# Expert tiles of the second layer read from two tables, nine full tiles ahead of the last rows, with a new order of the stage before and drains on GpSimd

### Which function is being tuned?

```python
x = x + _L0_conv_ref(_ln_c(x), ...)              # linear attention
t = t + _L0_ffn_ref(_ln_t(t), Wg, W1, W2)        # 8 experts, top 2
x = x + _L1_conv_ref(_ln_c(x), kernel, bias)     # 3x3, 8 groups
t = t + _L1_ffn_ref(_ln_t(t), Ws, bs, W1, b1, W2, b2)

# _L1_ffn_ref
probs = softmax(xt @ Ws + bs)
prob_max, routes = max(probs), argmax(probs)
y[e] = gelu(xt @ W1[e] + b1[e]) @ W2[e] + b2[e]
out = y[routes] * prob_max
```

### Which lines change?

Two tables replace one. After the second unit is placed, `early_tiles` counts the full tiles of 128 rows that each expert has in the first 16 columns and lists the first nine of them; `late_tiles`, which VectorE runs behind the output of tile 0 of the mixture, lists the rest. SyncE loads the first nine tiles once 16 columns are scattered, issues all eight fills itself after the eighth load, and waits for the other scatters, the fills and the second table before the tenth. The order of several steps of the convolution stage changes on PE, VectorE and ScalarE, PE gets 20 products whose result nobody reads (`keep_busy`), GpSimd two drains, and the second layer's loop has two peeled rounds instead of one.

```diff
+EARLY_UNITS = 2
+EARLY_COLUMNS = UNIT[EARLY_UNITS - 1][1]
+EARLY = -(-(EARLY_COLUMNS * P - E * (P - 1)) // P)
...
-            peeled = 2 - l
+            peeled = 2
@@ SyncE
-                for e in range(E // 2):
+                for e in range(E):
                     sp.reg_load(fills[e], fill_at[0:1, e:e + 1])
...
                 def step(part, t):
+                    if isinstance(t.j, int) and t.j == UNROLL[1]:
+                        fill_regions()
+                    if isinstance(t.j, int) and t.j == EARLY:
+                        sp.wait_ge(exp_tab_ready, 3)
+                        sp.wait_ge(void_filled, 16 * (E + 1))
+                        sp.wait_ge(row_scattered[1], 16 * (ALL - EARLY_COLUMNS))
                     t.wait(sp, ym_ready, UNROLL[1])
                     sp.reg_load(at_row[t.u], row_tab[0:1, bass.ds(t.j, 1)])
                     if isinstance(t.j, int) and t.j == 0:
-                        sp.wait_ge(void_filled, 16 * (E + 1))
-                        sp.wait_ge(row_scattered, 16 * ALL)
+                        sp.wait_ge(row_scattered[0], 16 * EARLY_COLUMNS)
...
             load_experts(1, W1b, W2b)
-            fill_regions()
             load_rows()
@@ GpSimd
-                        bounds_check=E * CAP - 1, oob_is_err=False).then_inc(row_scattered, 16)
+                        bounds_check=E * CAP - 1, oob_is_err=False).then_inc(row_scattered[k >= EARLY_UNITS], 16)
...
             pool.memset(void[:, P + 1:P + 2], float(NOWHERE)).then_inc(void_ready, 1)
+            pool.drain()
             wait_outputs(pool, 0)
...
             for k in range(UNITS):
                 scatter_rows(k)
+            pool.drain()
             mixture(1)
@@ PE
+            def keep_busy(n):
+                for _ in range(n):
+                    pe.matmul(bank[4][:, :], ones[:, :], ones[:, None, :].to_broadcast([P, 4, P]), start=True, stop=True)
...
-            convolve(0, 3, (0,))
             for g in (0, 1):
                 logits(1, 0, g)
-            convolve(0, 3, (1, 2))
+            convolve(0, 3)
...
             convolve(1, 0, (2,))
+            turn_half("CT", 1, "conv", 2)
             for g in (2, 3):
                 logits(1, 0, g)
-            turn_half("CT", 1, "conv", 2)
...
             turn_tokens(1, 1, 1)
+            logits(1, 1, 0)
             convolve(1, 2, (2,))
-            for g in (0, 1):
-                logits(1, 1, g)
+            logits(1, 1, 1)
...
             turn_back(1, 3)
+            keep_busy(4)
             rank(3)
             turn_tokens(1, 1, 3)
+            keep_busy(2)
             logits(1, 1, 3)
+            keep_busy(6)
             rank(4)
+            keep_busy(8)
             mixture(1)
@@ ScalarE (and the same wait in VectorE's "expert" part)
                     if part == "expert":
+                        if l and isinstance(t.j, int) and t.j == EARLY:
+                            act.wait_ge(exp_tab_ready, 3)
...
-            turned_tokens(1, 0, (2, 3))
+            turned_tokens(1, 0, (2,))
             prepare(1, 2)
+            turned_tokens(1, 0, (3,))
...
             exp_unit(4)
-            fills = [act.alloc_register(f"fill{e}") for e in range(E // 2, E)]
-            act.wait_ge(void_ready, 1)
-            act.wait_ge(fill_ready, 1)
-            for e in range(E // 2, E):
...
-                act.dma_start(sorted_rows[bass.ds(at, P), :], void[:, :]).then_inc(void_filled, 16)
             load_table(ACT.Gelu)
@@ VectorE: tile_rows becomes
+            def early_tiles():
+                then(v.tensor_tensor(cnt[:, 0, :], region[:, EARLY_UNITS, :], region[:, 0, :], ALU.subtract))
+                then(v.tensor_copy(cnt_i[:, :], cnt[:, 0, :]))
+                then(v.tensor_scalar(cnt_i[:, :], cnt_i[:, :], 7, None, ALU.arith_shift_right))
+                then(v.tensor_copy(cnt[:, 1, :], cnt_i[:, :]))
+                spread_counts()                       # 3 operations
...
+                tiles_from(0, EARLY, cnt[:, 2:3, :], 0.0)      # 7 operations
+
+            def late_tiles():
+                then(v.tensor_tensor(cnt[:, 0, :], region[:, UNITS, :], region[:, 0, :], ALU.subtract))
+                then(v.tensor_scalar(cnt_i[:, :], cnt[:, 0, :], float(P - 1), None, ALU.add))
+                then(v.tensor_scalar(cnt_i[:, :], cnt_i[:, :], 7, None, ALU.arith_shift_right))
+                then(v.tensor_copy(cnt[:, 0, :], cnt_i[:, :]))
+                then(v.tensor_tensor(cnt[:, 1, :], cnt[:, 0, :], taken[:, :], ALU.subtract))
+                spread_counts()
...
+                tiles_from(EARLY, NTILE[1], cnt[:, 2:3, :], starts[:, 0:1])
...
                         ins.then_inc(ym_ready, 1)
+                        if l and isinstance(t.j, int) and t.j == 0:
+                            late_tiles()
...
+            place_unit(0)
             row_scales(1)
-            place_unit(0)
             pad(1, 2)
             choose_unit(1)
+            add_choices(1, 3)
+            variances("conv3", 1, 1e-6)
             weigh_unit(1)
-            prepare(1, 3)
+            scales("conv3", 1)
+            apply("conv3", 1)
             convolved(1, 0)
...
             row_scales(2)
+            early_tiles()
             choose_unit(2)
...
             choose_unit(3)
+            add_convolved(1, 3)
             place_unit(3)
+            convolved_statistics(1, 3)
+            variances(*row_norm(4), 1e-5)
             weigh_unit(3)
-            convolved(1, 3)
-            row_scales(4)
+            scales(*row_norm(4))
             choose_unit(4)
             place_unit(4)
             weigh_unit(4)
-            tile_rows()
             mixture(1)
```

More of the change, by code:

```diff
@@ L157, in program @@
         void = sb("void", [P, WIDE])
+        taken, left_at, starts = sb("taken", [P, E]), sb("left_at", [P, E]), sb("starts", [P, E + 1])
         def pairs_of(xpad, at, n):
@@ L234, in program @@
         row_normal, weight_ready, place_ready = sem("row_normal"), sem("weight_ready"), sem("place_ready")
-        fill_ready, row_scattered = sem("fill_ready"), sem("row_scattered")
+        fill_ready, row_scattered = sem("fill_ready"), (sem("row_scattered_early"), sem("row_scattered_late"))
         row_loaded = [sem(f"row_loaded{u}") for u in range(UNROLL[1])]
@@ L490, in store_rows @@
                     sp.dma_start(tokens(rows)[s], xd[:, s * NT:(s + 1) * NT, :]).then_inc(rows_stored, 16)
-            fills = [sp.alloc_register(f"fill{e}") for e in range(E // 2)]
+            fills = [sp.alloc_register(f"fill{e}") for e in range(E)]
             at_row = [sp.alloc_register(f"row_of_tile{u}") for u in range(UNROLL[1])]
@@ L1228, in _ @@
             exp_unit(4)
-            fills = [act.alloc_register(f"fill{e}") for e in range(E // 2, E)]
-            act.wait_ge(void_ready, 1)
-            act.wait_ge(fill_ready, 1)
-            for e in range(E // 2, E):
-                act.reg_load(fills[e - E // 2], fill_at[0:1, e:e + 1])
-                at = act.snap(fills[e - E // 2], min_val=0, max_val=E * CAP - P)
-                act.dma_start(sorted_rows[bass.ds(at, P), :], void[:, :]).then_inc(void_filled, 16)
             load_table(ACT.Gelu)
@@ L1356, in place_unit, with spread_counts @@
                 v.tensor_copy(place[:, r], pos_f[:, 0, r]).then_inc(place_ready, 1)
-            def tile_rows():
-                m = COLUMNS[1]
-                tall = [P, m, E]
+            def spread_counts():
+                then(v.tensor_tensor(cnt2[:, :, :], before[:, :, :], cnt[:, 1:2, :].to_broadcast([P, E, E]), ALU.mult))
+                then(v.tensor_reduce(cnt[:, 4, :], cnt2[:, :, :], AX, ALU.add))
+                then(v.scalar_tensor_tensor(cnt[:, 3, :], cnt[:, 4, :], 1.0 / P, cnt[:, 1, :], ALU.mult, ALU.add))
@@ new lines, in tiles_from @@
+            def tiles_from(a, b, step_, first_row):
+                m = b - a
+                tall = [P, m, E]
+                then(v.tensor_tensor(past[:, 0:m, :], slot_no[:, 0:m, None].to_broadcast(tall), cnt[:, 3:4, :].to_broadcast(tall), ALU.is_ge))
+                then(v.tensor_reduce(tab[:, 3, 0:m], past[:, 0:m, :], AX, ALU.add))
+                v.tensor_scalar(exp_tab[:, 1, a:b], tab[:, 3, 0:m], float(E - 1), None, ALU.min)
+                then(v.tensor_tensor(past[:, 0:m, :], past[:, 0:m, :], step_.to_broadcast(tall), ALU.mult))
+                then(v.tensor_reduce(tab[:, 0, 0:m], past[:, 0:m, :], AX, ALU.add))
+                then(v.scalar_tensor_tensor(tab[:, 1, 0:m], slot_no[:, 0:m], float(P), tab[:, 0, 0:m], ALU.mult, ALU.add))
+                v.tensor_scalar(row_tab[:, a:b], tab[:, 1, 0:m], first_row, float(E * CAP), ALU.add, ALU.min).then_inc(exp_tab_ready, 1)
@@ new lines, in early_tiles @@
+            def early_tiles():
[4 more added lines that the diff above has]
+                spread_counts()
+                v.tensor_scalar(cnt[:, 2, :], cnt[:, 1, :], -float(P), float(CAP), ALU.mult, ALU.add)
```

(13 more changed lines are left out.)

### What does the profiler show before the change?

How to read it: one execution, slowest core, us unless ns; L and a number is a source line. 1 busy time by engine, 2 the same in 40 slices (tenths; PEclk the granted TensorE clock), 3 DMA queues, 4 the chain that set the end, 5 groups by cost and what they waited for, 6 DMA issues and landing times. The chain is left out here.

```text
span 515.0 us, 11081 instructions
## 1 busy us (share of the span) xinstructions
PE 408.1 (79%) x2851; PEld 359.6 (70%) x2851; DVE 284.1 (55%) x1041; ACT 289.9 (56%) x728; POOL 233.4 (45%) x250
## 2 busy tenths in 40 slices
PE   2999999547699999999997017987889509999990
PEld 2566769546599999899997015665667408999990
DVE  6968446888244444444444244737674543667660
ACT  4584655853366666666664022135356717888880
POOL 2006400055445454444542777777365732455551
PEclk9999899755599999999999557988889757999996
DMA  7910000020122222322222112221672253333310
GB/s 196 311 58 0 0 1 2 1 124 41 33 65 66 67 67 62 72 62 66 67 64 55 51 52 53 55 52 52 196 240 74 103 155 106 106 103 101 101 43 0
DMA packets 44800, 40.20 MB, mean 78 GB/s; under 512 B 7637, under 2 KB 39642, under 8 KB 44512
## 3 DMA queue, kind: packets, MB, share of 16 engines
q1 hardware_dynamic: 37088, 24.05, 15.9%
q0 software_dynamic: 7104, 15.26, 11.2%
q10 hardware_dynamic: 576, 0.53, 0.4%
HBM read 25.51 MB, written 14.75 MB: 78 GB/s over the span
## 5 line engine op out<-in xcount | busy, mean ns | idle before, releaser
L834 PE MATMUL bank<-xgT,hidden 128*128 128x128 f32 x880 | 119.9, 281 | 0.3 <-ACT hidden L1116 0.2
L841 PE MATMUL bank<-ws,hidden 128*128 128x128 f32 x880 | 118.1, 278 | 0.5 <-issue 0.5
L834 PEld LDWEIGHTS bank<-xgT,hidden 128*128 128x128 f32 x880 | 110.5, 197 | 0.8 <-issue 0.8
L841 PEld LDWEIGHTS bank<-ws,hidden 128*128 128x128 f32 x880 | 107.8, 193 | 1.4 <-issue 0.6
L621 POOL DMA_INDIRECT xg<-rows,src x71 | 68.7, 968 | 76.3 <-PE bank L825 48.5
L582 POOL DMA_INDIRECT xd<-by_slot,pos_i x64 | 61.4, 959 | 28.7 <-issue 19.2
L1593 DVE TENSOR_SCALAR y<-bank,wt 128x128 f32<-128x128 f32 x71 | 24.9, 351 | 81.2 <-PE bank L841 80.1
L1105 ACT ACTIVATE hidden<-bank 128x512 f32<-128x512 f32 x71 | 42.4, 597 | 44.2 <-PE bank L834 44.2
L628 POOL DMA_INDIRECT result<-xd,to x39 | 38.4, 983 | 47.3 <-DVE to L1603 30.6
L1100 ACT ACTIVATE hidden<-bank,b_cols 128x128 f32<-128x128 f32 x156 | 44.6, 368 | 12.6 <-PE bank L834 12.6
L1576 DVE COPY ws<-w 128x512 f32 x110 | 49.8, 452 | 0.6 <-issue 0.6
(11 more groups left out here) (200 smaller groups left out, 729.9 us busy)
## 6 DMA issues: line engine op xcount, KB each, us to landing
w<-in_L_ffn_W SPq DMA_DIRECT2D x16, 512.0 KB, 6.1
ws<-sorted_rows SPq DMA_DIRECT2D x39, 129.0 KB, 2.1
by_slot<-y SPq DMA_DIRECT2D x71, 64.0 KB
rows<-xd SPq DMA_DIRECT2D x2, 1040.0 KB, 5.0
X<-in_x SPq DMA_DIRECT2D x8, 256.0 KB, 5.7
xg<-rows,src POOLq DMA_INDIRECT x71, 2.6
xd<-by_slot,pos_i POOLq DMA_INDIRECT x64, 2.5
sorted_rows<-void SPq DMA_DIRECT2D x5, 129.0 KB, 3.4
```

The costliest lines, as they stand in the source:

```text
L834: ins = pe.matmul(to_, w1_tile[t.r][:, k * P:(k + 1) * P], xgT[t.r][:, :], start=True, stop=True)
L841: ins = pe.matmul(p_y[t.r][:, 0:P], hT[t.r][:, k * P:(k + 1) * P], w2_tile[t.r][:, k, :], start=(k == 0), stop=(k == FC - 1))
```

### How fast was the old version?

| what | value |
|---|---|
| median of 3 runs | 514.98 us (513.77 to 516.63) |
| the profiled execution, its own time | 517.0 us |
| its span | 515.0 us |
| PE busy | 408.1 us (79%) |
| VectorE, ScalarE, GpSimd busy | 284.1, 289.9, 233.4 us |
| PE busy, 390 to 400 us | 10.00 us, granted clock 1.00 |
| PE busy, 400 to 410 us | 6.04 us, granted clock 1.00 then 0.68 |
| PE busy, 410 to 420 us | 0.88 us, granted clock 0.50 |
| PE busy, 420 to 430 us | 4.32 us, granted clock 0.50 |
| PE busy, 430 to 500 us | 70.00 us, granted clock 0.98 to 1.00 |
| last expert output leaves VectorE | 503.28 us |

### What was expected?

At the step into the second layer's experts no engine was taken as the bound: PE waits 12.28 us for its first row tile. Sum: 515 - 11.5 - 1 - 2 + 3.5 + 1 = 505 us, range 500.5 to 510.

### Did it help?

New time over old: 0.967, so faster.

The changed kernel takes 498.68 us (median of 4 runs, 497.87 to 500.39) against 515.47 us of the kernel before beside it: ratio 0.967, 95% interval 0.9645 to 0.9695. The forecast was 505 us, range 500.5 to 510. The span of the profiled execution goes from 515.0 to 497.3 us.

What follows compares the result with a forecast made beforehand.

Steps and rivals of the forecast that it cites:

- The direction: Whole kernel: chances of 0.92 for faster by over 0.5%, 0.04 for within 0.5% and 0.04 for slower.
- The start of the first tile: Step into the second layer's experts: first nine tiles need only first-half rows; first up-product near 415 instead of 426.6, 11.5 us earlier.
- The drains: Counted together with the extra waits and longer straight-line code as a cost of 1 us.
- The new order: Convolution stage: new order and filler products together save perhaps 1 us of the last unit's chain.
- The clock of the first tiles: First up-products, at half clock before (1.91 instead of 1.06 us): about 2 us come off if the clock holds.
- The second table: In VectorE's stream behind tile 0, with more operations on fewer columns: PE loses some 3.5 us.
- The other side: Tables and fillers on the path, half clock behind tile 0, ninth tile waiting for fills: 518 us; chance of slower 0.04.

### Why the time fell further than forecast

Main cause of the outcome: the time fell by 16.8 us because three parts of the change are worth some 6 us each, and the forecast gave nearly all its gain to one of them. The new order of the convolution stage alone made the kernel before 6.2 us faster (ratio 0.9879), one drain on GpSimd alone 5.8 us (ratio 0.9887), and the two tables bring 5.7 us net in the traces (9.2 and 1.4 us gained up to the first output, 4.9 us lost behind it). The direction was forecast rightly; the time, 498.68 us, lies below the range of 500.5 to 510 us. That it lies only 1.8 us below is luck in part: the tables were forecast at 10 us net and brought 4.3 us less, which hides a part of the 12 us that order and drains brought beyond their terms.

How far the parts add up stays open. Taken out of the changed kernel one at a time, drains, order and tables cost 3.3, 2.9 and 3.6 us by the ratios, 9.8 us together and not 17; each of these differences has an interval from near 0 to 6 or 7 us, and the changed kernel was not run again beside those runs.

**The start of the first tile.** The prediction took the row of 12.28 us of waiting and had the first nine tiles free of the last scatters, fills and table, with a first up-product near 415 us instead of 426.6 us. The mechanism held, and the early table took 3.95 us in an idle time of VectorE, of which 1.76 us was left. Counted from the place of the last rows, the first up-product came after 12.93 us before and 3.74 us after, 9.2 us saved where 11.5 us were forecast. The other 2.3 us are the fillers: eight products of 512 columns took 3.34 us at half clock ahead of the first transpose. Without fillers the distance was 1.45 us. In the trace with the old order put back the clock was 1.00 there, the same eight took 1.89 us and the distance was 2.28 us.

**The drains, the step that failed.** The prediction put "the extra waits, longer straight-line code and drains" at a cost of 1 us. The drains saved 6.0 us instead. From the last expert output to the end of the span the kernel before takes 11.7 us; with one drain before the mixture and nothing else changed it takes 5.7 us, and with both drains taken out of the changed kernel 11.7 us again. The clue stood in the trace of before and was not read: a DRAIN on GpSimd stands behind the program, took 10.43 us in the kernel before and ended the span; with the drains added it takes 4.45 us. Their work moved to earlier places. In the kernel before, GpSimd waits 13 us there for its first output, and the one drain fits in: it took 11.65 us and ended at 427.1 us, 5.4 us ahead of the first output. In the changed kernel the first output comes earlier and the drain does hold GpSimd up: it ends at 421.8 us, and the first output, ready at 415.46 us, is issued only at 422.73 us.

```profile
422.73 0.98 POOL L636 DMA_INDIRECT result<-xd,to  x1 [8.82 <-DVE to L1647]
```

No other engine is later for it: the first two outputs leave VectorE 5.78 us apart with the drains and 5.80 us without them, and GpSimd has caught up by 427 us.

**The new order, also sized wrongly.** The prediction gave order and fillers together 1 us "of the last unit's chain". It looked only at the last unit, 392 us and later, and the gain is made earlier. In the old order PE waited 3.08 us for normalised rows near 355 us, and the granted clock was 0.62 from 354 to 363 us and 0.61 from 372 to 375 us; in the new order both stretches have 1.00. All three traces with the old order (the kernel before, the same with a drain, and the changed kernel with the old order put back) show 0.62 in the first stretch, and all five with the new order 1.00. By the place of the last rows it is 6.0 us, by the run of the order alone 6.2 us. Put back into the changed kernel, the old order cost only 2.8 us in one profile. But the profile of the changed kernel has half clock from 345 to 351 us and that one has not; against the traces of the new order that have full clock there, the old order places the last rows 7.5 us later.

**The clock of the first tiles.** About 2 us were forecast. Between the first up-product and the first output 1.4 us came off, since the first products took 1.13 us and not 2.04 us. This is what the fillers bought: without them the first product took 2.05 us and this stretch 5.93 us, where it is 3.69 us with them. So the 11.5 us at the start and the 2 us of clock could not both be had; with or without fillers 10.6 us came off up to the first output, where 13.5 us were forecast.

**The second table.** 3.5 us of loss were forecast, and 4.9 us measured. The table takes 4.5 us of VectorE, PE idles 3.21 us, and the next up-product runs at half clock, 2.05 us instead of 1.06 us. The term left out the clock: without fillers, where the products behind the gap ran at full speed, the loss was 3.5 us, as forecast. The Trainium skill, in "TensorE: Matmul & The Clock Gate", section "HAM oscillation — how this bites in real kernels", says that a wait for data can leave the next work of PE on the slow clock; this row agrees, and so do the two other traces with fillers and two tables (2.05 and 2.04 us behind gaps of 3.23 and 3.21 us), but in the kernel without fillers the product behind the same gap of 3.21 us took 1.13 us, so it does not come every time.

**The other side.** The way to a slower kernel, with both tables and all fillers on the path, half clock behind the gap (4 us) and the ninth tile waiting for fills, came in small part. The early table is ready at 386.36 us and lay on no path. Of the fillers the last eight did, and paid for themselves up to the first output. The half clock behind the gap came and cost some 1.5 us (4.9 against 3.5 us). From the third output on they are 1.9 us apart again, so no tile waited for fills.

The parts of the forecast and of the trace side by side: start 11.5 and 9.2 us, order 1 and 6.0, clock 2 and 1.4, second table -3.5 and -4.9, drains and the rest -1 and +6.0; 10 and 17.7 us.

### What carries over to other kernels?

Read the stretch behind the last useful instruction as a stage of its own, and look there for the DRAIN of each queue: where GpSimd has issued some 200 DMAs, a drain placed in one of its long waits can shorten the end of the program. A change of order in a stage is sized over the whole stage, with the granted clock of each stretch, since a short wait of PE is paid again in slow products behind it. Products that only keep the clock up have two sides: here the last eight delayed the first useful product by 2.3 us and gave back 2.2 us up to the first output, so they were worth nothing.

### What did the hardware show that was not expected?

- A drain on GpSimd, placed before its last 39 DMAs, took 6.0 us off the end of the program, and two drains took off no more. The DRAIN behind the program took 10.43 us with 206 DMAs issued since the last one and 4.45 us with 39. From GpSimd's last work to a DRAIN's end it was 3.2, 5.9, 7.9 to 8.9, 8.2 and 9.2 us behind 39, 71, 96, 167 and 206 DMAs. What GpSimd does inside it no trace shows. The Trainium skill, in "DMA: Bandwidth & Descriptors", section "SWDGE vs HWDGE vs iDMA", says that descriptors of GpSimd's DMAs are computed in software on that engine; whether the DRAIN's time goes back to their upkeep is open.
- Twenty filler products did not hold the clock, but brought it back. In the changed kernel it was 0.53 between 405 and 410 us although PE was busy all the time, and 1.00 from 410 to 415 us:

```profile
400.00:405.00 5.00, 3.48 (x17) 2.36 (x18) 3.46 (x22) 4.93 (x12) 3.43 (x5) 0.78 0.22 79
405.00:410.00 5.00, 5.00 (x19) 1.95 (x17) 2.98 (x17) 2.40 (x5) 3.79 (x4) 0.53 0.45 158
```

  With the same fillers and the old order put back it was 1.00 all the way from 400 to 420 us, and without fillers 0.50 from 400 to 410 us. The ratios, 0.967 with fillers and 0.9598 without, come from different sets of runs, and their intervals do not meet (0.9645 to 0.9695, 0.9562 to 0.9634). Up to the first output the fillers cost nothing on balance, behind it 1.5 us if the half clock behind the gap is theirs, which one trace without them does not show.
- With the same order of the convolution stage, traces differ by some 3 us by where a half-clock stretch falls. From 345 to 351 us the clock was 0.50 in the profiles of the changed kernel and of that with one table, and 1.00 in three others of the new order, and their last rows are placed at 407.1 to 407.7 us and at 404.4 us. Each is one execution of another kernel; whether executions of one kernel differ so no pair of profiles shows, though their times are up to 5 us apart.
